# Gated attention block with routed experts on Trainium2: experts computed transposed, the selection spread by one matmul, the router on the uncentred residual

## The chip, the cores and the metric

The kernel runs on the 8 cores of one Trainium2 chip, each core with its own eighth of the rows of x and no exchange between cores. The metric is the device time in microseconds of the slowest core. Below, TensorE is PE in the profile (its weight loads PEld), VectorE is DVE, ScalarE is ACT, GpSimd is POOL, and SyncE is SP.

## The reference

The first half is a cross-attention with 16 heads of 64 over 512 context rows, one key and value head shared by all, beside a gated feed-forward of width 512. The second half, on which this change works, routes each row to 4 of 8 experts (the 4 best of those in the 2 best of 4 pairs) and adds a shared expert:

```python
x = x + tanh(g_xattn) * xattn(_layernorm(x), ctx)          # first half
x = x + tanh(g_ffn) * ffn(_layernorm(x))                   # second half
# ffn, H = 128, E = 8 experts of I = 64, N = 1024 rows (128 per core)
scores = sigmoid(x @ gate_w.T)
scores_c = scores + correction_bias
# the 2 groups (of 4, two experts each) with the greatest sums stay; the 4 best experts in them are chosen
topk_w = scores[topk] / (sum(scores[topk]) + 1e-20) * 2.5
g = einsum('nh,ehi->eni', x, Wg); u = einsum('nh,ehi->eni', x, Wu)
y = einsum('eni,eih->enh', silu(g) * u, Wd)
out = einsum('enh,ne->nh', y, cw) + silu(x @ Wg_s) * (x @ Wu_s) @ Wd_s
```

## The kernel before

Each engine has one hand-ordered stream of instructions in `flamingo_gated_moe`, and semaphores join them. A core holds 128 rows (one per partition), so every stage of the second half is one tile of 128 rows.

The first half loads the context, x and the weights, projects, and then runs eight units of two heads; a unit's exponentials (L501, L503) lie on ACT, the low halves of the split (L229) on POOL, the maxima (L665) on DVE, and scores and outputs on PE. It ends with the output projection into `b_w`: `block_output(range(0, u - 2))` is five float32 matmuls, then comes the transpose of the last unit (L355), a copy on ACT (`output_transposed`, L494), and three more matmuls, the last of which increments `w_done`. In this kernel every float32 matmul stands as two MATMUL records in the trace and every transpose as one.

The second half, called the tail below, then goes so. DVE forms the residual `x1` (L715) and `xc`, which is `x1` less its row mean (L717), and takes the variance (L719, L720). PE transposes `xc` (L440); ACT copies it to `xcT` (L560) and takes the square root of the variance (L562); DVE inverts it to `rstd2` (L722). PE multiplies `xcT` into the up weights of experts 0 to 3, the shared expert with the router's 8 columns, the gate weights of all experts, and the up weights of experts 4 to 7; the rows stay on partitions. ACT loads the table of the sigmoid (L564), makes the scores `sc` (L567), loads the table of Silu (L569), and makes `sg` in two halves (L573) and `ss` (L575). DVE ranks the scores in eight small steps (L732 to L742) and ends with the eight weights `sel` (L746). POOL multiplies the first half of `h` (L234), DVE the second (L751); DVE scales both by `sel` into `hc` (L758). Then four transposes on PE (L456), two copies on ACT (L579) and the down projection of four float32 matmuls with the shared expert's among them lead to `outt` (L770) and to the transfer that stores it. PE also runs matmuls on a tile of zeros, `warm`: 14 at the start, 4 after `w_done`, 10 after the expert matmuls.

`step` on DVE issues an instruction and waits for its own end; L239 is the helper `mm`, through which most matmuls go.

Of the kernel before, what the change touches and what calls it, by code (L numbers as in the profile page):

```python
# [17 lines left out]
def flamingo_gated_moe(nc, x, ctx_in, par, wq_d, wf1_d, wof2_d, wgus_d, wd_d, wds_d, out, dims):  # L18
# [29 lines left out]
    WARMUPS, WARMUPS_END, WARMUPS_ROUTE, WARM_ROWS = 14, 4, 10, 16  # L48

    with ExitStack() as stack:  # L50
# [70 lines left out]
        x1_sum = sb("x1_sum", [P, 1])  # L121
        stats2, mv2, std2, rstd2 = sb("stats2", [P, 6]), sb("mv2", [P, 2]), sb("std2", [P, 1]), sb("rstd2", [P, 1])
        xc = sb("xc", [P, DIM])
        xcT = sb("xcT", [P, P])
# [5 lines left out]
        sg, us, h = sb("sg", [P, E, I]), sb("us", [P, EP, I]), sb("h", [P, E, I])  # L130
        ss, hs = sb("ss", [P, I]), sb("hs", [P, I])
        hc = sb("hc", [P, E, I])
        hT = sb("hT", [P, EP, P])
        hsT = sb("hsT", [I, P])
# [28 lines left out]
        xc_ready, xcT_done, xcT_ready = sem("xc_ready"), sem("xcT_done"), sem("xcT_ready")  # L163
        rstd2_ready, sc_ready = sem("rstd2_ready"), sem("sc_ready")
        g_done, u_done, sh_done = sem("g_done"), sem("u_done"), sem("sh_done")
        ss_ready, us_ready, h_ready = sem("ss_ready"), sem("us_ready"), sem("h_ready")
        sg_ready, h_ready_dve = sem("sg_ready"), sem("h_ready_dve")
        hc_ready, hcT_done, hT_ready = sem("hc_ready"), sem("hcT_done"), sem("hT_ready")
        hs_ready, hsT_done, hsT_ready, so_done = sem("hs_ready"), sem("hsT_done"), sem("hsT_ready"), sem("so_done")
# [65 lines left out]

        @block.tensor
        def _(pe):
# [202 lines left out]
            nc.tensor.transpose(b_xc[:, 0:P], xc[:, :], ident[:, :]).then_inc(xcT_done, 1)  # L440
            pe.wait_ge(ld_g, 16)
            pe.wait_ge(xcT_ready, 1)
            UW = E * I // 2
            mm(b_u[0][:, 0:UW], xcT[:, :], wgus[:, E * I:E * I + UW]).then_inc(u_done, 1)
            mm(b_s[:, 0:2 * I + E], xcT[:, :], wgus[:, C_SHARED:C_ROUTER + E]).then_inc(sh_done, 1)
            mm(b_g, xcT[:, :], wgus[:, 0:E * I]).then_inc(g_done, 1)
            mm(b_u[1][:, 0:UW], xcT[:, :], wgus[:, E * I + UW:2 * E * I]).then_inc(u_done, 1)
            for _ in range(WARMUPS_ROUTE):
                mm(bX[0:WARM_ROWS, :], warm[:, :], warm[:, 0:1].broadcast_to([P, 512]))


            for half in range(2):
                pe.wait_ge(hc_ready, half + 1)
                for i in range(EP // 2):
                    e0 = half * EP + 2 * i
                    last = nc.tensor.transpose(b_hT[half][:, i * P:(i + 1) * P],  # L456
                                               hc[:, e0:e0 + 2, :].rearrange("p e i -> p (e i)"), ident[:, :])
                last.then_inc(hcT_done, 1)
            pe.wait_ge(hs_ready, 1)
            nc.tensor.transpose(b_hsT[0:I, 0:P], hs[:, :], ident[:, :]).then_inc(hsT_done, 1)  # L460
            pe.wait_ge(ld_d, 32)
            for p in range(EP):
                if p == 0:
                    pe.wait_ge(hT_ready, 1)
                elif p == EP // 2:

                    pe.wait_ge(us_ready, 1)
                    pe.wait_ge(hsT_ready, 1)
# [6 lines left out]
        def _(act):  # L475
# [85 lines left out]
            act.wait_ge(var_ready, len(NORMS) + 1)
            nc.scalar.activation(std2[:, :], mv2[:, 1:2], ACT.Sqrt, bias=eps[:, 0:1]).then_inc(std_ready, 1)  # L562

            nc.scalar.activation(idle[:, 1:2], eps[:, 0:1], ACT.Sigmoid)  # L564
            act.wait_ge(sh_done, 1)
# [5 lines left out]
            for half in range(2):  # L571
                es, cols = slice(half * EP, (half + 1) * EP), slice(half * EP * I, (half + 1) * EP * I)
                nc.scalar.activation(sg[:, es, :], b_g[:, cols].rearrange("p (e i) -> p e i", i=I), ACT.Silu,  # L573
                                     scale=rstd2[:, :]).then_inc(sg_ready, 1)
            nc.scalar.activation(ss[:, :], b_s[:, 0:I], ACT.Silu, scale=rstd2[:, :]).then_inc(ss_ready, 1)  # L575
            for half in range(2):
                act.wait_ge(hcT_done, half + 1)
                pp = slice(half * EP // 2, (half + 1) * EP // 2)
                nc.scalar.activation(hT[:, pp, :], b_hT[half][:, 0:EP // 2 * P].rearrange("p (k q) -> p k q", q=P),  # L579
                                     ACT.Copy).then_inc(hT_ready, 1)  # L580
            act.wait_ge(hsT_done, 1)
            nc.scalar.activation(hsT[:, :], b_hsT[0:I, 0:P], ACT.Copy).then_inc(hsT_ready, 1)

        @block.vector
        def _(dve):
# [163 lines left out]
            dve.wait_ge(u_done, 2)  # L749
            dve.wait_ge(sg_ready, 2)  # L750
            nc.vector.scalar_tensor_tensor(h[:, EP:E, :], b_u[1][:, 0:EP * I].rearrange("p (e i) -> p e i", i=I), rstd2[:, :],  # L751
                                           sg[:, EP:E, :], ALU.mult, ALU.mult).then_inc(h_ready_dve, 1)

            dve.wait_ge(chain, chosen)
# [73 lines left out]
```

## Time and profile before

| | |
|---|---|
| time, three runs | 55.29, 53.34 and 55.48 us (median 55.29) |
| the profiled execution's own time | 53.68 us |
| its span, slowest core (cores 50.3 to 51.9) | 51.9 us |
| outside the span | 53.68 - 51.9 = 1.78 us |
| busy: PE, ACT, DVE, POOL | 85%, 71%, 58%, 36% of the span |
| granted TensorE clock | 1.00 on every core |

The busy shares cover the whole span. The tail runs from about 39.8 us to the end, and in it the engines take turns.

### The profile page before, as it was taken

Reading aid. Unit: us, or ns where it says so; the run is one execution under the profiler, and the core shown is the slowest. Engines: PE = TensorE matmul, PEld = TensorE weight load, DVE = VectorE, ACT = ScalarE, POOL = GpSimd, SP = SyncE. Lnnn points to the kernel's source line nnn. Section 1 sums busy time; section 2 is a strip of 40 time slices with the busy share of each in tenths; the row PEclk is TensorE's granted clock in tenths of the full one; section 3 lists DMA queues with packets and bytes.
Section 4 is the critical chain, followed back from the end, with each engine's and each line's share of the span. In section 5 each row is a group of like instructions: output and inputs, shape, how many; then the busy total and the mean of one; then the engine's idle time right before and its main releaser. Section 6 shows DMA issues by size and latency. Waiting matters only on the chain.

```text
span 51.9 us, 1158 instructions; the slowest of 8 cores (50.3 to 51.9 us)
## 1 busy us (share of the span) xinstructions
PE 44.1 (85%) x417; PEld 29.6 (57%) x417; DVE 30.2 (58%) x86; ACT 37.0 (71%) x83; POOL 18.5 (36%) x29
## 2 busy tenths in 40 slices
PE   3999750798898999989999999999999789958910
PEld 0333130796677677647484858899997174406700
DVE  3109940059999998996474748635231645887220
ACT  0743870199999999999999999998862299936000
POOL 4700000000000859698979797944400000050000
PEclk9999999999999999999999999999999999999999
DMA  0499397999622300000000000000000000000001
GB/s 0 126 234 120 107 330 226 322 339 327 232 86 60 76 0 0 13 0 0 0 0 0 19 0 6 0 0 13 0 0 0 0 0 0 0 0 0 0 0 51
DMA packets 1685, 3.49 MB, mean 67 GB/s; under 512 B 208, under 2 KB 1040, under 8 KB 1680
## 3 DMA queue, kind: packets, MB, share of 16 engines
q1 hardware_dynamic: 1392, 3.25, 22.1%
q10 hardware_dynamic: 288, 0.17, 1.1%
q8 instruction: 3, 0.05, 0.4%
q14 instruction: 2, 0.02, 0.1%
HBM read 3.16 MB, written 0.07 MB: 62 GB/s over the span
## 4 chain that ended last, share of the span: by engine, by line
PE 45%; ACT 21%; DMA 15%; DVE 8%; issue 4%; SPq 2%; DVEq 0%
PE ps L239 19%; DMA wq<-in_wq 15%; PE ps L304 6%; ACT p L501 5%; ACT ph L503 5%; PE ps L293 5%; PE ps L341 3%; PE ps L339 3%; PE ps L343 3%; ACT L569 2%; DVE mx L665 2%; ACT qb L489 2%; PE ps L355 2%; PE ps L336 2%; DVE qa L657 2%
## 5 line engine op out<-in xcount | busy, mean ns | idle before, releaser
L229 POOL TENSOR_TENSOR pl<-p,ph 128x512 f16<-128x512 f32 x14 | 16.1, 1158 | 18.3 <-ACT ph L503 18.3
L665 DVE TENSOR_REDUCE mx<-ps 128x2 f16<-128x1024 f32 x8 | 9.8, 1222 | 2.3 <-PE ps L239 2.3
L501 ACT ACTIVATE p<-ps 128x512 f32<-128x512 f32 x16 | 9.7, 607 | 0.2
L239 PE MATMUL ps<-warm 128*16 128x512 f16 x28 | 8.4, 457 | 0.9 <-POOL warm L208 0.9
L503 ACT ACTIVATE ph<-ps 128x512 f16<-128x512 f32 x15 | 9.1, 608 | 0.0
L341 PE MATMUL ps<-vm,ph 128*128 128x64 f16 x60 | 6.4, 195 | 0.0
L304 PE MATMUL ps<-qb,kb 65*128 65x256 f16 x32 | 6.1, 272 | 0.3 <-ACT qb L489 0.2
L339 PE MATMUL ps<-vm,ph 128*128 128x65 f16 x60 | 6.3, 193 | 0.0
L343 PE MATMUL ps<-vm,pl 128*128 128x65 f16 x60 | 6.3, 192 | 0.0
L293 PE MATMUL ps<-qa,ka 128*128 128x256 f16 x32 | 6.1, 272 | 0.0
L239 PEld LDWEIGHTS ps<-warm 128*16 128x16 f16 x28 | 2.7, 103 | 5.6 <-issue 2.9
L339 PEld LDWEIGHTS ps<-vm,ph 128*128 128x128 f16 x60 | 5.7, 97 | 0.2
L341 PEld LDWEIGHTS ps<-vm,ph 128*128 128x128 f16 x60 | 5.6, 97 | 0.1
L343 PEld LDWEIGHTS ps<-vm,pl 128*128 128x128 f16 x60 | 5.6, 99 | 0.0
L657 DVE TENSOR_TENSOR qa<-ps,qa 64x384 f16<-64x384 f32 (+1 forms) x6 | 3.1, 511 | 3.2 <-ACT qa L484 3.1
L239 PE MATMUL ps<-ka,qa 128*128 128x512 f16 x16 | 4.8, 383 | 0.1
L484 ACT ACTIVATE qa<-ps 64x384 f16<-64x384 f32 (+1 forms) x6 | 2.7, 448 | 2.7 <-PE ps L239 2.6
L239 PE MATMUL ps<-xnT,wq 128*128 128x128 f32 x16 | 2.2, 281 | 2.3 <-DMA wq<-in_wq 2.3
L234 POOL TENSOR_TENSOR h<-sg,us 128x256 f32<-128x256 f32 x1 | 0.8, 767 | 8.5 <-ACT sg L573 8.5
L304 PEld LDWEIGHTS ps<-qb,kb 65*128 65x128 f16 x32 | 2.7, 97 | 1.7 <-issue 1.3
L293 PEld LDWEIGHTS ps<-qa,ka 128*128 128x128 f16 x32 | 2.7, 97 | 1.7
L239 PEld LDWEIGHTS ps<-xnT,wq 128*128 128x128 f32 x16 | 2.0, 191 | 2.6 <-DMA wq<-in_wq 2.5
(118 smaller groups left out, 75.2 us busy)
## 6 DMA issues: line engine op xcount, KB each, us to landing
wof<-in_wof SPq DMA_DIRECT2D x1, 768.0 KB, 10.8
wgus<-in_wgus SPq DMA_DIRECT2D x1, 580.0 KB, 11.7
wq<-in_wq SPq DMA_DIRECT2D x1, 512.0 KB, 7.7
wf<-in_wf SPq DMA_DIRECT2D x1, 512.0 KB, 8.6
cs<-in_ctx SPq DMA_DIRECT2D x2, 128.0 KB, 3.0
wd<-in_wd SPq DMA_DIRECT2D x1, 256.0 KB, 10.8
qb<-qa SPq DMA_DIRECT2D x2, 96.0 KB, 2.0
pars<-in_par ACTq DMA_DIRECT2D x1, 103.0 KB, 3.2
```

Of the source, the lines that this page charges most:

```text
L229: nc.gpsimd.tensor_tensor(pl[:, n % PSLOTS, :], p32[:, n % PSLOTS, :], ph[:, n % PSLOTS, :], ALU.subtract).then_inc(pl_ready, 1)
L239: return nc.tensor.matmul(o, l, r, start=start, stop=stop)
L293: nc.tensor.matmul(o[:, i * 2 * P:(i + 1) * 2 * P], ka[:, k0:k0 + P], qa[:, hs, :], start=(i == 0), stop=False, skip_group_check=True)
L304: last = nc.tensor.matmul(o[:, i * 2 * P:(i + 1) * 2 * P], kb[:, k0:k0 + P], qb[:, hs, :], start=False, stop=True, skip_group_check=True)
L339: nc.tensor.matmul(o[:, ones], ph[:, n % PSLOTS, c0:c0 + P], vm[:, t, 0:OW], start=first, stop=False, skip_group_check=True)
L341: nc.tensor.matmul(o[:, h * OW:h * OW + DH], ph[:, n % PSLOTS, c0:c0 + P], vm[:, t, OW:VW], start=False, stop=False, skip_group_check=True)
L343: last = nc.tensor.matmul(o[:, ones], pl[:, n % PSLOTS, c0:c0 + P], vm[:, t, 0:OW], start=False, stop=end, skip_group_check=True)
L484: last = nc.scalar.activation(qa[0:DH, 2 * a + h:2 * b:2, :], o[h * DH:(h + 1) * DH, :, :], ACT.Copy)
L501: last = nc.scalar.activation(p32[:, n % PSLOTS, :], bank_of(n), ACT.Exp, scale=SM_SCALE)
L503: last = nc.scalar.activation(ph[:, n % PSLOTS, :], bank_of(n), ACT.Exp, scale=SM_SCALE)
L657: last = nc.vector.tensor_tensor(qa[DH:P, hs, :], o[h * DH:(h + 1) * DH, :, :], qa[0:DH, hs, :], ALU.subtract)
L665: nc.vector.tensor_reduce(mx[:, hs], bM, AX_X, ALU.max).then_inc(mx_ready, 1)
```

## The change

The router's scores come from `x1` itself, transposed at once, times a weight from which the mean is taken out beforehand: one matmul of `centre` (the unit matrix less 1/128) with the router's 8 columns, `wr`, late in the first half, with its copy on ACT. The rest of the tail works on the normalised residual `xn2`, which POOL makes after it has also made `rstd2`, as the variance plus eps to the power -0.5. `xn2` is transposed and copied, and the expert matmuls take it as the moving operand with the weights stationary, so gates and ups come out transposed, and no transposes of `hc` follow. The weights are rearranged on the host so that each tile of 128 partitions holds 16 columns of each of the 8 experts; one pattern of weights over partitions then serves every tile. `sel` is written 16 times per expert (128 columns) and transposed by one matmul with the unit matrix, and its copy `selT` scales the ups. The square root, and with it one table load of ACT in the tail, is gone; the idle call that brought the table of the square root late in the first half now brings the sigmoid's. Of the zero matmuls, 2 of 4 stay after `w_done` and the 10 in the tail are dropped. `PAIRS` is 2 and `SPREAD` 16. The removed lines that the diff leaves out stand in the kernel above.

```diff
-    WARMUPS, WARMUPS_END, WARMUPS_ROUTE, WARM_ROWS = 14, 4, 10, 16
+    WARMUPS, WARMUPS_END, WARM_ROWS = 14, 2, 16
...
-        b_w, b_xc = bank[3], bank[6]
-        b_g, b_u, b_s = bank[0], [bank[5], bank[1]], bank[2]
-        b_hT, b_hsT = [bank[4], bank[7]], bank[6]
-        b_so, b_d = bank[5], bank[3]
+        b_w, b_x1, b_wr = bank[3], bank[6], bank[0]
+        b_r, b_xn = bank[2], bank[4]
+        b_g, b_u, b_gu = [bank[0], bank[7]], [bank[1], bank[4]], bank[5]
+        b_sel, b_so, b_d = bank[6], bank[2], bank[3]
...
+            nc.gpsimd.tensor_scalar(centre[:, :], ident[:, :], 1.0, 1.0 / DIM, ALU.mult, ALU.subtract).then_inc(centre_set, 1)
+            nc.gpsimd.memset(mhalf[:, :], -0.5).then_inc(mhalf_set, 1)
...
-            pool.wait_ge(us_ready, 1)
-            pool.wait_ge(sg_ready, 1)
-            nc.gpsimd.tensor_tensor(h[:, 0:EP, :], sg[:, 0:EP, :], us[:, :, :], ALU.mult).then_inc(h_ready, 1)
+            pool.wait_ge(mhalf_set, 1)
+            pool.wait_ge(var2_ready, 1)
+            nc.gpsimd.tensor_tensor(rstd2[:, :], var2[:, :], mhalf[:, :], ALU.pow).then_inc(rstd2_ready, 1)
+            pool.wait_ge(rstd2_ready, 1)
+            nc.gpsimd.tensor_scalar(xn2[:, :], x1[:, :], mv2[:, 0:1], rstd2[:, :], ALU.subtract, ALU.mult).then_inc(xn2_ready, 1)
...
+            pe.wait_ge(ld_g, 16)
+            pe.wait_ge(centre_set, 1)
+            mm(b_wr[:, 0:E], centre[:, :], wgus[:, C_ROUTER:C_ROUTER + E]).then_inc(wr_done, 1)
             transpose_output(u)
             block_output(range(u - 2, u))
             block_output([u]).then_inc(w_done, 1)
...
-            pe.wait_ge(xc_ready, 1)
...
+            pe.wait_ge(x1_ready, 1)
+            nc.tensor.transpose(b_x1[:, 0:P], x1[:, :], ident[:, :]).then_inc(x1T_done, 1)
+            pe.wait_ge(wr_ready, 1)
+            pe.wait_ge(x1T_ready, 1)
+            mm(b_r[:, 0:E], x1T[:, :], wr[:, :]).then_inc(r_done, 1)
+
+            pe.wait_ge(xn2_ready, 1)
+            nc.tensor.transpose(b_xn[:, 0:P], xn2[:, :], ident[:, :]).then_inc(xn2T_done, 1)
+            pe.wait_ge(xn2T_ready, 1)
+
+            def experts(half, part):
+                for k in range(PAIRS):
+                    w0 = part * E * I + (half * PAIRS + k) * P
+                    last = mm((b_g, b_u)[part][half][:, k * P:(k + 1) * P], wgus[:, w0:w0 + P], xn2T[:, :])
+                last.then_inc((g_done, u_done)[part], 1)
+
+            experts(0, 0)
+            experts(0, 1)
+            for part in range(2):
+                last = mm(b_gu[0:I, part * P:(part + 1) * P], wgus[:, C_SHARED + part * I:C_SHARED + (part + 1) * I], xn2T[:, :])
+            last.then_inc(gu_done, 1)
+            pe.wait_ge(sel_ready, 1)
+            mm(b_sel[:, 0:P], sel[:, 0:P], ident[:, :]).then_inc(sel_done, 1)
+            experts(1, 1)
+            experts(1, 0)
             pe.wait_ge(ld_d, 32)
             for p in range(EP):
-                if p == 0:
...
+                if p % 2 == 0:
+                    pe.wait_ge(hc_ready, p // 2 + 1)
+                if p == 2:
+                    pe.wait_ge(hs_ready, 1)
                     mm(b_so[:, 0:DIM], hsT[:, :], wds[:, :]).then_inc(so_done, 1)
-                    pe.wait_ge(hT_ready, 2)
-                last = mm(b_d[:, 0:DIM], hT[:, p, :], wd[:, p, :], start=(p == 0), stop=(p == EP - 1))
+                last = mm(b_d[:, 0:DIM], hcT[:, p, :], wd[:, p, :], start=(p == 0), stop=(p == EP - 1))
...
-            nc.scalar.activation(idle[:, 0:1], eps[:, 0:1], ACT.Sqrt)
+            nc.scalar.activation(idle[:, 0:1], eps[:, 0:1], ACT.Sigmoid)
             output_transposed(UNITS - 2)
+            act.wait_ge(wr_done, 1)
+            nc.scalar.activation(wr[:, :], b_wr[:, 0:E], ACT.Copy).then_inc(wr_ready, 1)
             output_transposed(UNITS - 1)
-            act.wait_ge(xcT_done, 1)
...
+            act.wait_ge(x1T_done, 1)
+            nc.scalar.activation(x1T[:, :], b_x1[:, 0:P], ACT.Copy).then_inc(x1T_ready, 1)
+            act.wait_ge(r_done, 1)
             act.wait_ge(rstd2_ready, 1)
-            nc.scalar.activation(sc[:, :], b_s[:, 2 * I:2 * I + E], ACT.Sigmoid, scale=rstd2[:, :]).then_inc(sc_ready, 1)
+            nc.scalar.activation(sc[:, :], b_r[:, 0:E], ACT.Sigmoid, scale=rstd2[:, :]).then_inc(sc_ready, 1)
+            act.wait_ge(xn2T_done, 1)
+            nc.scalar.activation(xn2T[:, :], b_xn[:, 0:P], ACT.Copy).then_inc(xn2T_ready, 1)
 
             nc.scalar.activation(idle[:, 2:3], eps[:, 0:1], ACT.Silu)
-            act.wait_ge(g_done, 1)
...
+            def gate_experts(half):
+                act.wait_ge(g_done, half + 1)
+                nc.scalar.activation(sgT[:, half * PAIRS:(half + 1) * PAIRS, :],
+                                     b_g[half][:, 0:PAIRS * P].rearrange("p (k q) -> p k q", q=P), ACT.Silu).then_inc(sg_ready, 1)
+
+            gate_experts(0)
+            act.wait_ge(gu_done, 1)
+            nc.scalar.activation(ssT[:, :], b_gu[0:I, 0:P], ACT.Silu).then_inc(ss_ready, 1)
+            act.wait_ge(sel_done, 1)
+            nc.scalar.activation(selT[:, :], b_sel[:, 0:P], ACT.Copy).then_inc(selT_ready, 1)
+            gate_experts(1)
...
-            step(nc.vector.scalar_tensor_tensor(x1[:, :], b_w[:, 0:DIM], tg[:, 0:1], xs[:, :], ALU.mult, ALU.add,
-                                                accum_out=x1_sum[:, :]))
-            nc.vector.scalar_tensor_tensor(xc[:, :], x1_sum[:, :].broadcast_to([P, DIM]), -1.0 / DIM, x1[:, :], ALU.mult,
-                                           ALU.add).then_inc(xc_ready, 1)
+            nc.vector.scalar_tensor_tensor(x1[:, :], b_w[:, 0:DIM], tg[:, 0:1], xs[:, :], ALU.mult, ALU.add).then_inc(x1_ready, 1)
+            dve.wait_ge(x1_ready, 1)
             step(nc.vector.bn_stats(stats2[:, :], x1[:, :]))
-            nc.vector.bn_aggr(mv2[:, :], stats2[:, :]).then_inc(var_ready, 1)
...
+            step(nc.vector.bn_aggr(mv2[:, :], stats2[:, :]))
+            nc.vector.tensor_scalar(var2[:, :], mv2[:, 1:2], EPS, None, ALU.add).then_inc(var2_ready, 1)
...
-            chosen = mark(nc.vector.scalar_tensor_tensor(sel[:, 0:E], rank[:, :], float(TOPK), sc[:, :], ALU.is_lt, ALU.mult))
...
+            nc.vector.scalar_tensor_tensor(sel[:, 0:P].rearrange("p (e r) -> p e r", e=E),
+                                           rank[:, :].unsqueeze(2).broadcast_to([P, E, SPREAD]), float(TOPK),
+                                           sc[:, :].unsqueeze(2).broadcast_to([P, E, SPREAD]), ALU.is_lt,
+                                           ALU.mult).then_inc(sel_ready, 1)
+
+            dve.wait_ge(sel_ready, 1)
+            step(nc.vector.tensor_reduce(wsum[:, :], sel[:, 0:P + 1:SPREAD], AX_X, ALU.add))
             step(nc.vector.reciprocal(wsum[:, :], wsum[:, :]))
             scaled = mark(nc.vector.tensor_scalar(routed_scale[:, :], wsum[:, :], ROUTE_SCALE, tg[:, 1:2], ALU.mult, ALU.mult))
+            dve.wait_ge(ss_ready, 1)
+            nc.vector.tensor_tensor(hsT[:, :], b_gu[0:I, P:2 * P], ssT[:, :], ALU.mult).then_inc(hs_ready, 1)
+            dve.wait_ge(selT_ready, 1)
+            for half in range(2):
+                pp = slice(half * PAIRS, (half + 1) * PAIRS)
+                dve.wait_ge(u_done, half + 1)
+                nc.vector.tensor_tensor(hT[:, pp, :], b_u[half][:, 0:PAIRS * P].rearrange("p (k q) -> p k q", q=P),
+                                        selT[:, :].unsqueeze(1).broadcast_to([P, PAIRS, P]), ALU.mult).then_inc(h_step, 1)
+                dve.wait_ge(h_step, half + 1)
+                dve.wait_ge(sg_ready, half + 1)
+                nc.vector.tensor_tensor(hcT[:, pp, :], hT[:, pp, :], sgT[:, pp, :], ALU.mult).then_inc(hc_ready, 1)
...
-        return np.asarray(a).transpose(1, 0, 2).reshape(DIM, -1)
+        return np.asarray(a).reshape(E, DIM, -1, P // E).transpose(1, 2, 0, 3).reshape(DIM, -1)
...
-        "wd": rows(Wd.reshape(E * I, DIM)),
+        "wd": rows(Wd.reshape(E, -1, P // E, DIM).transpose(1, 0, 2, 3).reshape(E * I, DIM)),
```

## Rows read from the trace of the kernel before

**Rows 1.** The chain that ended last, in order of time: start us, us, what.
```profile
41.73 1.07 issue
```
**Rows 2.** Timeline of core 5, PE from 36 us: start us, us, engine, line.
```profile
36.14 1.03 PE L336 MATMUL ps<-v,p 128*128 128x65 f32 x8
37.52 1.28 PE L239 MATMUL ps<-wof,oT 128*128 128x128 f32 x10
38.75 1.02 PE L239 MATMUL ps<-wof,oT 128*128 128x128 f32 x6
...
40.66 0.33 PE L440 MATMUL ps<-ident,xc 128*128 128x128 f32 x1
...
48.32 0.48 PE L239 MATMUL ps<-wds,hsT 64*128 64x128 f32 x2
...
48.74 0.71 PE L239 MATMUL ps<-wd,hT 128*128 128x128 f32 x4
```
**Rows 3.** Timeline of core 5, DVE and ACT from the residual to the scores.
```profile
39.80 0.35 DVE L715 SCALAR_TENSOR_TENSOR x<-ps,tg,xs 128x128 f32<-128x128 f32 x1 [1.73 <-PE ps L239]
...
40.41 0.28 DVE L719 BATCH_NORM_STATS2 stats<-x 128x6 f32<-128x128 f32 x1
...
40.73 0.18 DVE L720 BATCH_NORM_AGGREGATE mv<-stats 128x2 f32<-128x6 f32 x1
41.03 0.28 ACT L560 ACTIVATE xcT<-ps 128x128 f32<-128x128 f32 x1 [1.80 <-PE ps L440]
...
41.51 1.28 ACT L564 ACT_TABLE_LOAD   x1
...
42.91 0.25 ACT L567 ACTIVATE sc<-ps,rstd 128x8 f32<-128x8 f32 x1
```
**Rows 4.** Timeline of core 5, DVE, first and last of the routing steps.
```profile
43.19 0.17 DVE L739 TENSOR_TENSOR scc<-sc,pars 128x8 f32<-128x8 f32 x1 [0.48 <-ACT sc L567]
...
45.19 0.74 DVE L746 SCALAR_TENSOR_TENSOR sel<-rank,sc 128x8 f32<-128x8 f32 x1
```
**Rows 5.** Timeline of core 5, the second table load and the experts' elementwise work.
```profile
43.18 1.28 ACT L569 ACT_TABLE_LOAD   x1
...
44.58 0.82 ACT L573 ACTIVATE sg<-ps,rstd 128x256 f32<-128x256 f32 x2
...
45.29 0.31 ACT L575 ACTIVATE ss<-ps,rstd 128x64 f32<-128x64 f32 x1
45.85 0.47 DVE L751 SCALAR_TENSOR_TENSOR h<-ps,rstd,sg 128x256 f32<-128x256 f32 x1
46.24 0.74 DVE L758 TENSOR_TENSOR hc<-h,sel 128x256 f32<-128x256 f32 x2
...
47.18 0.72 ACT L579 ACTIVATE hT<-ps 128x256 f32<-128x256 f32 x2 [1.58 <-PE ps L456]
...
49.54 0.35 DVE L770 SCALAR_TENSOR_TENSOR outt<-ps,routed_scale,base 128x128 f32<-128x128 f32 x1 [0.35 <-PE ps L239]
```
**Rows 6.** POOL's groups by line and shape: busy us, mean ns, idle before.
```profile
L229 POOL TENSOR_TENSOR pl<-p,ph 128x512 f16<-128x512 f32 x14 | 16.1, 1157 | 18.1 <-ACT ph L503 18.1
L234 POOL TENSOR_TENSOR h<-sg,us 128x256 f32<-128x256 f32 x1 | 0.7, 724 | 8.5 <-ACT sg L573 8.5
L213 POOL TENSOR_SCALAR_AFFINE_SELECT ident<-ident 128x128 f32<-128x128 f32 x1 | 0.3, 292 | 0.2 <-POOL ident L210 0.2
...
L217 POOL MEMSET eps<- 128x1 f32 x1 | 0.1, 98 | 0.0
```
**Rows 7.** Timeline of core 0, where POOL and DVE meet.
```profile
45.36 0.76 POOL L234 TENSOR_TENSOR h<-sg,us 128x256 f32<-128x256 f32 x1 [8.48 <-ACT sg L573]
45.37 0.17 DVE L746 SCALAR_TENSOR_TENSOR sel<-rank,sc 128x8 f32<-128x8 f32 x1
```
**Rows 8.** Timeline of core 5, PE: zero matmuls at either end, one idle gap.
```profile
0.90 5.40 PE L239 MATMUL ps<-warm 128*16 128x512 f16 x14 [0.90 <-POOL warm L208]
...
9.24 0.71 PE L239 MATMUL ps<-xnT,wq 128*128 128x128 f32 x4 [2.25 <-DMA wq<-in_wq]
...
43.57 2.34 PE L239 MATMUL ps<-warm 128*16 128x512 f16 x10
```

More of the change, by code:

```diff
@@ L31, in flamingo_gated_moe @@
     EP = E // 2
+    PAIRS = EP // 2
+    SPREAD = P // E
     OW = DH + 1
@@ L120, in flamingo_gated_moe @@
         x1 = sb("x1", [P, DIM])
[L121 to L124, printed above, removed]
+        stats2, mv2, var2, rstd2 = sb("stats2", [P, 6]), sb("mv2", [P, 2]), sb("var2", [P, 1]), sb("rstd2", [P, 1])
+        xn2 = sb("xn2", [P, DIM])
+        x1T, xn2T = sb("x1T", [P, P]), sb("xn2T", [P, P])
+        centre, wr = sb("centre", [P, P]), sb("wr", [P, E])
         sc, scc, choice = sb("sc", [P, E]), sb("scc", [P, E]), sb("choice", [P, E])
@@ L127, in flamingo_gated_moe @@
         diff_g, diff = sb("diff_g", [P, NG, NG]), sb("diff", [P, E, E])
-        sel = sb("sel", [P, E + 1])
+        sel, selT = sb("sel", [P, P + 1]), sb("selT", [P, P])
         wsum, routed_scale = sb("wsum", [P, 1]), sb("routed_scale", [P, 1])
[L130 to L134, printed above, removed]
+        sgT, hT = sb("sgT", [P, EP, P]), sb("hT", [P, EP, P])
+        hcT = sb("hcT", [P, EP, P])
+        ssT, hsT = sb("ssT", [I, P]), sb("hsT", [I, P])
+        mhalf = sb("mhalf", [P, 1])
         base = sb("base", [P, DIM])
@@ L162, in flamingo_gated_moe @@
         w_done = sem("w_done")
[L163 to L169, printed above, removed]
+        x1_ready, x1T_done, x1T_ready = sem("x1_ready"), sem("x1T_done"), sem("x1T_ready")
+        centre_set, wr_done, wr_ready = sem("centre_set"), sem("wr_done"), sem("wr_ready")
+        mhalf_set = sem("mhalf_set")
+        var2_ready, rstd2_ready, xn2_ready = sem("var2_ready"), sem("rstd2_ready"), sem("xn2_ready")
+        xn2T_done, xn2T_ready = sem("xn2T_done"), sem("xn2T_ready")
+        r_done, sc_ready, sel_ready, sel_done = sem("r_done"), sem("sc_ready"), sem("sel_ready"), sem("sel_done")
+        g_done, u_done, gu_done, selT_ready = sem("g_done"), sem("u_done"), sem("gu_done"), sem("selT_ready")
+        sg_ready, ss_ready, h_step = sem("sg_ready"), sem("ss_ready"), sem("h_step")
+        hc_ready, hs_ready, so_done = sem("hc_ready"), sem("hs_ready"), sem("so_done")
         d_done, out_ready, stored = sem("d_done"), sem("out_ready"), sem("stored")
@@ L436, in _ @@
                 mm(bX[0:WARM_ROWS, :], warm[:, :], warm[:, 0:1].broadcast_to([P, 512]))
-            pe.wait_ge(xc_ready, 1)
[L440 to L458, printed above, removed]
@@ L459, in _ @@
-            pe.wait_ge(hs_ready, 1)
-            nc.tensor.transpose(b_hsT[0:I, 0:P], hs[:, :], ident[:, :]).then_inc(hsT_done, 1)
+            pe.wait_ge(x1_ready, 1)
[5 more added lines that the diff above has]
+            nc.tensor.transpose(b_xn[:, 0:P], xn2[:, :], ident[:, :]).then_inc(xn2T_done, 1)
@@ L461, in _ @@
+            last.then_inc(gu_done, 1)
[3 more added lines that the diff above has]
+            experts(1, 0)
             pe.wait_ge(ld_d, 32)
             for p in range(EP):
-                if p == 0:
[L464 to L468, printed above, removed]
+                if p % 2 == 0:
+                    pe.wait_ge(hc_ready, p // 2 + 1)
+                if p == 2:
+                    pe.wait_ge(hs_ready, 1)
@@ L554, in _ @@
                     output_transposed(u - 2)
-            nc.scalar.activation(idle[:, 0:1], eps[:, 0:1], ACT.Sqrt)
+            nc.scalar.activation(idle[:, 0:1], eps[:, 0:1], ACT.Sigmoid)
             output_transposed(UNITS - 2)
+            act.wait_ge(wr_done, 1)
+            nc.scalar.activation(wr[:, :], b_wr[:, 0:E], ACT.Copy).then_inc(wr_ready, 1)
             output_transposed(UNITS - 1)
-            act.wait_ge(xcT_done, 1)
-            nc.scalar.activation(xcT[:, :], b_xc[:, 0:P], ACT.Copy).then_inc(xcT_ready, 1)
@@ L561, in _ @@
[L561 to L565, printed above, removed]
+            act.wait_ge(x1T_done, 1)
+            nc.scalar.activation(x1T[:, :], b_x1[:, 0:P], ACT.Copy).then_inc(x1T_ready, 1)
+            act.wait_ge(r_done, 1)
             act.wait_ge(rstd2_ready, 1)
-            nc.scalar.activation(sc[:, :], b_s[:, 2 * I:2 * I + E], ACT.Sigmoid, scale=rstd2[:, :]).then_inc(sc_ready, 1)
+            nc.scalar.activation(sc[:, :], b_r[:, 0:E], ACT.Sigmoid, scale=rstd2[:, :]).then_inc(sc_ready, 1)
@@ L569, in _ @@
+            act.wait_ge(xn2T_done, 1)
+            nc.scalar.activation(xn2T[:, :], b_xn[:, 0:P], ACT.Copy).then_inc(xn2T_ready, 1)
             nc.scalar.activation(idle[:, 2:3], eps[:, 0:1], ACT.Silu)
-            act.wait_ge(g_done, 1)
[L571 to L582, printed above, removed]
+            def gate_experts(half):
+                act.wait_ge(g_done, half + 1)
+                nc.scalar.activation(sgT[:, half * PAIRS:(half + 1) * PAIRS, :],
+                                     b_g[half][:, 0:PAIRS * P].rearrange("p (k q) -> p k q", q=P), ACT.Silu).then_inc(sg_ready, 1)
@@ L601, in _ @@
             nc.vector.memset(kb[DH:OW, :], -1.0)
-            nc.vector.memset(sel[:, E:E + 1], 1e-20)
+            nc.vector.memset(sel[:, P:P + 1], 1e-20)
             def statistics(i):
@@ L745, in _ @@
             ranks(rank[:, :], choice[:, :], diff[:, :, :], E)
-            chosen = mark(nc.vector.scalar_tensor_tensor(sel[:, 0:E], rank[:, :], float(TOPK), sc[:, :], ALU.is_lt, ALU.mult))
[L749 to L754, printed above, removed]
@@ L755, in _ @@
-            for half in range(2):
-                dve.wait_ge((h_ready, h_ready_dve)[half], 1)
-                es = slice(half * EP, (half + 1) * EP)
-                nc.vector.tensor_tensor(hc[:, es, :], h[:, es, :], sel[:, es].unsqueeze(2).broadcast_to([P, EP, I]),
-                                        ALU.mult).then_inc(hc_ready, 1)
-            dve.wait_ge(ss_ready, 1)
-            nc.vector.scalar_tensor_tensor(hs[:, :], b_s[:, I:2 * I], rstd2[:, :], ss[:, :], ALU.mult, ALU.mult).then_inc(hs_ready, 1)
@@ L762, in _ @@
-            step(nc.vector.tensor_reduce(wsum[:, :], sel[:, :], AX_X, ALU.add))
+            nc.vector.scalar_tensor_tensor(sel[:, 0:P].rearrange("p (e r) -> p e r", e=E),
[3 more added lines that the diff above has]
+            dve.wait_ge(sel_ready, 1)
```

6 lines of the change are left out of this document (removed).

## The prediction

> **What bounds the kernel now.** The busy shares say PE 85%, but they mix two programs. I read the chain that ended last first. Up to 39.8 us it is nearly all PE, with matmuls behind each other; behind that point it changes engine at almost every piece, and its longest piece is 1.07 us of "issue" [rows 1], which is no wait for data: it lies inside ACT's load of the sigmoid table at L564, 1.28 us [rows 3]. So I read the tail from the timeline, engine by engine, and asked at each step who comes last. In order: `x1` at 39.80, `xcT` at 41.03, table load at 41.51, scores at 42.91 [rows 3], eight routing steps from 43.19 to the start of `sel` at 45.19 [rows 4], then `h`, `hc`, transposes, copies [rows 5], the down projection [rows 2], and `outt` at 49.54 [rows 5]. The tail is a relay in which each handover counts in full, and 2% of the time, 1.07 us, is less than one table load. That is also about what a measurement of this kernel can tell from no change.
>
> **The sum.** Its axis is core 5's before, with span 51.9 and own time 53.68. I walk the new tail forward, first as if `w_done` came when it does now, then add the delay.
>
> **Variance to xn2.** `x1` ends at 40.15. `xc` is gone, so the statistics start after it: 0.28 from 40.18, the aggregate 0.18 [rows 3] from 40.50, and one more small DVE step for `var2`, 0.17 like L739 [rows 4], to 40.88 with 0.03 between steps. Now POOL. A handover to it takes about 0.14 (the first half of L573, which began at 44.58 and takes near 0.46, released L234 at 45.18) [rows 5, 7]. The power on one column has no row. Bounds: 0.10 (a memset of one column) and 0.72 (the product of 256 columns) [rows 6]. L234 and L229 give (1157-724)/256 = 1.7 ns a column over a fixed 0.29, which is also the 0.29 of L213. I take 0.40: fixed part and some arithmetic, nearest to L213. `rstd2` stands at 41.42. POOL waits for itself, 0.2 (idle ahead of L213), and makes `xn2`, 128 columns with one tensor input: bounds 0.29 and 0.29 + 128 x 1.7 ns = 0.51, taken 0.40 [rows 6]. It ends at 42.02.
>
> **To the gates.** Transpose 0.08 later with 0.33 as L440 [rows 2], to 42.43; copy 0.28 as L560 [rows 3], to 42.75. The Silu load starts at 42.78; from load to first gate is 44.58 - 43.18 = 1.40 [rows 5], so 44.18. The six expert and shared matmuls that these gates need are 12 records at 0.11 each (ten took 1.28, about 0.3 of it the last one's own) [rows 2]: 1.3 us from 42.9 to 44.2, the gate's four done by 43.6. They hide under the load; without that cover they would cost up to 1.3. Then `ssT` 0.35 later (the step from one 0.4 half to the next operation in the pair of L573) [rows 5], and `selT` some 0.27 after it, 44.80 to 45.08.
>
> **The other branch.** The transpose of `x1` starts at 40.24 (two zero matmuls less in the way), copy to 40.89, router matmul to about 41.44. The score waits for `rstd2` as well, 41.42, so it starts at 41.52 and ends at 41.77. Before it was 42.91 to 43.16 [rows 3]: 1.39 us earlier: here the dropped square root and sigmoid load are seen. ACT could take Sigmoid at once because its table came at the end of the first half, where the square root's came before, at the same cost. The routing steps take 2.00 from the first to `sel` [rows 4]: 41.80 to 43.80. `sel` is now 128 columns wide, 0.3 in place of 0.17 (core 0) [rows 7], then one matmul of two records, 0.4: 44.58. This branch is early by 0.2 at `selT`. Of the new waits two have work behind them: PE's for `sel` holds back the second half's experts, and ACT's for `rstd2` the copy of `xn2` and the Silu load; by the sum neither comes first (44.1 against 44.2; 41.5 against 42.4).
>
> One detail can eat this slack. On core 5 `sel` took 0.74, on core 0 0.17, and each time POOL's product of the first half of `h` began within 0.01 us of it [rows 4, 5, 7]: whichever came first was not held. Now `scc` (two inputs in SBUF) would start at 41.80 while POOL makes `xn2` until 42.02, so 0.2 is at stake, less the slack: nothing. With `xn2` at its upper bound it is 0.1. The Trainium skill says the same in "SBUF — State Buffer", section "Who interferes with whom": a VectorE instruction with two SBUF inputs and a GpSimd instruction that reads SBUF exclude each other for the whole instruction, by order of issue. By that rule, the trace agrees (0.74 against 0.17) and the sum stays.
>
> **To the end.** DVE then has four operations: two of PSUM against SBUF (0.47 as L751) and two within SBUF (a pair takes 0.74, so one 0.41 and the next 0.33 behind it) [rows 5]. `hT` starts at 45.12, `hcT` at 45.62, second `hT` 45.95, second `hcT` 46.45 to 46.86. The second half's gates and ups are four matmuls (0.9 us) behind the `sel` matmul and the gate copy ends near 45.5: hidden. `hsT` and the three `wsum` steps lie ahead of `hT` on DVE, in its wait for `selT`; they might push it 0.05. PE starts 0.08 later: shared, then two down matmuls, six records, 5 x 0.11 + 0.38 = 0.93 (the four at 48.74 took 0.71) [rows 2], to 47.87. `outt` starts 0.1 later, 47.97, against 49.54 [rows 5]. `base` lies beside the last four records as now. So the tail gains 1.57. Gone from the path are four transposes and two copies, in their place `sel`'s matmul and copy, beside the load.
>
> **What it costs ahead of w_done.** The `wr` matmul stands between five output matmuls and the last transpose on PE, which has no gap there: two records. Eight columns have no row; the nearest, 65 columns, takes 1.03 for eight records, so 0.11 each [rows 2]: 0.22. Lower bound nothing (if PE were waiting anyway, which the ten unbroken records speak against), upper 0.26. Its copy on ACT stands ahead of the last `oT` copy, for which the last matmul waits: 0.2 of ACT work in the 0.1 to 0.13 between matmul and transpose, so 0.08 more. Together 0.30, range 0 to 0.45. `centre` and `mhalf` are made on POOL at 2.5 us, before its first work at about 16 us; nothing is queued behind them. The rearranged weights are the same bytes in the same transfers: nothing.
>
> Gain 1.57 - 0.30 = 1.27. Span 50.6, own time 52.4. The three runs before lie at 53.34 to 55.48, and the profiled one is 1.61 below their median; the same gain on 55.29 gives the **54.0** of the forecast, and either level is possible for the runs to come.
>
> **Rivals.**
> 1. *POOL is dear.* Both POOL operations stand in series, and nothing else runs. At 0.72 each, 0.64 is lost, gain 0.6; at L229's 1.16 each, 1.5 is lost and the change breaks even (+0.25). For it: a power is more than a subtraction, and the tail has no slack there. Against: one column only, and a fixed 0.29 in all four rows. Around 54.7; 22%.
> 2. *The clock falls; slower.* The ten zero matmuls are dropped, and from about 40.5 to 42.9 PE has only two transposes and the router matmul. The granted clock stands at 1.00 everywhere, so I read spacings: the ten zero matmuls at 43.57 come every (2.34-0.38)/9 = 0.22 us, 2.4 GHz for 512 columns; the fourteen at the start average 5.40/14 = 0.39, mostly the 1.2 GHz level [rows 8]. After a gap of 2.25 us the four records at 9.24 took 0.71, exactly as the four at 48.74 [rows 2, 8]: one such gap did not lower it. If it falls by 42.9, records cost 0.22 and the cover of the load is too short: the twelve end at 45.6, `sel`'s matmul at 46.2 and its copy at 46.5, the second half's eight records at 47.8, its gates at 48.4, the last `hcT` at 48.85, six records of PE at 50.5, `outt` at 50.6, with the 0.30 50.9 against 49.54. 1.3 slower, 56.6; 12%. Decides: whether PE is at 2.4 GHz when `xn2T` arrives. The Trainium skill states in "TensorE: Matmul & The Clock Gate", section "What's actually happening", that the array's clock is gated to half unless recent activity releases it; the row at 9.24 shows a gap that did not trigger it.
> 3. *POOL is cheap.* Power 0.10, `xn2` 0.29: the gates come 0.4 sooner, but the score still waits for the router's matmul (41.44), so `selT` comes only 0.2 sooner; 53.8; 9%.
> 4. *It doesn't do what it says.* If Copy could not run under the sigmoid's table, ACT would load around `x1T`, `sc` and `xn2T`, two more loads, 2.6 us, on the path: 1.3 slower, 56.6. The copies of `oT` and `hT` under other tables had no load between, against it; 3%.
>
> The forecast (gain 0.9 to 1.7) has 54%, some 40 of it above 1.07. Faster by over 2%: 40 + 9 = 48%, rounded down for run-to-run doubt. Slower: rival 2 and 4, 15%. Within 2%: the rest, 37%. The range reaches from 53.34 less 1.6 (the cheap case with half of the 0.30 saved), 51.7, to 55.5, the highest run with POOL dear; 2 and 4 fall outside.
>
> **What would show it.** In the profile after: one ACT_TABLE_LOAD behind `w_done` and it lies between `xn2T` and `sgT`; the score starts near 41.8; POOL's power and `xn2` near 0.4 each; expert records every 0.11; `selT` right behind `ssT` and not later; `outt` near 48.3. Most likely wrong are the power and the handovers to and from POOL, which have one row each; the next is the clock.

## The result and the profile after

Four runs of the changed kernel took 54.37 to 56.71 us (median 54.95), those of the kernel before 53.18 to 55.48 (median 54.31). The ratio is **1.023, 95% interval 1.017 to 1.029: slower**, where faster was forecast; the interval lies above 1 on the whole, but whether the loss is over 2% stays open. The ratio leaves out executions in which one die ran slower than the other or which took over 1.5% more than the fastest, and so compares 54.37 and 54.61 with 53.18 and 53.34; the medians of all four runs are only 1.2% apart. The cores' own differences stay in, and these turn out to be the result.

First, the spans and mean granted clocks of the cores in the profiled execution (55.29 us; span 53.5):

```profile
core 0: 49.8 us, clock 1.000
core 1: 50.7 us, clock 1.000
core 2: 53.5 us, clock 0.933
core 3: 52.8 us, clock 0.926
core 4: 52.4 us, clock 0.967
core 5: 52.1 us, clock 0.927
core 6: 51.0 us, clock 1.000
core 7: 51.3 us, clock 0.967
```

Before, all eight stood at 1.000. Cores reach the tail at different times (38.3 to 40.0 us), so I compare the tail alone, from the start of `x1` to the start of `outt`. In the kernel before it takes 9.55 or 9.56 us on six cores and 9.73 or 9.74 on the two where `sel` was held [rows 3 to 5, 7]. After, the three cores at 1.000 take 8.92 each, 4 and 7 take 10.31 and 10.32, and 2, 3 and 5 take 11.24 to 11.39. The change does shorten the tail, by 0.64, but on five cores a lower clock then adds 1.4 to 2.5 us.

The timeline of core 0 after, which kept its clock; it answers to [rows 2 to 6]:

```profile
38.58 0.35 DVE L725 SCALAR_TENSOR_TENSOR x<-ps,tg,xs 128x128 f32<-128x128 f32 x1 [1.90 <-PE ps L248]
...
39.81 0.57 POOL L241 TENSOR_TENSOR rstd<-var,mhalf 128x1 f32<-128x1 f32 x1 [4.50 <-DVE var L729]
40.47 0.27 ACT L577 ACTIVATE sc<-ps,rstd 128x8 f32<-128x8 f32 x1 [0.83 <-POOL rstd L241]
40.48 0.81 POOL L243 TENSOR_SCALAR xn<-x,mv,rstd 128x128 f32<-128x128 f32 x1
...
41.34 0.33 PE L458 MATMUL ps<-ident,xn 128*128 128x128 f32 x1 [1.19 <-POOL xn L243]
...
42.00 1.28 ACT L581 ACT_TABLE_LOAD   x1
...
42.04 1.74 PE L248 MATMUL ps<-xn2T,wgus 128*128 128x128 f32 x12 [0.37 <-ACT xn2T L579]
...
43.41 0.36 ACT L584 ACTIVATE sgT<-ps 128x256 f32<-128x256 f32 x1
...
43.71 0.49 PE L248 MATMUL ps<-ident,sel 128*128 128x128 f32 x2
43.81 0.27 ACT L589 ACTIVATE ssT<-ps 64x128 f32<-64x128 f32 x1
...
44.23 0.28 ACT L591 ACTIVATE selT<-ps 128x128 f32<-128x128 f32 x1
...
47.50 0.35 DVE L773 SCALAR_TENSOR_TENSOR outt<-ps,routed_scale,base 128x128 f32<-128x128 f32 x1 [0.36 <-PE ps L248]
```

And of core 2, the slowest:

```profile
43.38 3.12 PE L248 MATMUL ps<-xn2T,wgus 128*128 128x128 f32 x12 [0.37 <-ACT xn2T L579]
...
46.42 0.80 PE L248 MATMUL ps<-ident,sel 128*128 128x128 f32 x2
...
47.02 1.91 PE L248 MATMUL ps<-xn2T,wgus 128*128 128x128 f32 x8
...
48.72 1.07 PE L248 MATMUL ps<-wd,hcT 128*128 128x128 f32 x4
```

The same twelve records take 3.12 us against 1.74. They no longer fit under the table load, and everything that hangs on them moves. Core 2 by stretches (us, PE busy (x), granted clock):

```profile
40.00:41.00 1.00, 0.67 (x3) 1.00 0.00 0
41.00:42.00 1.00, 0.36 (x2) 1.00 0.00 0
42.00:43.00 1.00, 0.32 (x1) 0.94 0.00 0
43.00:44.00 1.00, 0.63 (x4) 0.50 0.00 0
```

PE is busy a third of the time from 41 to 43 us, and just before 43 the granted clock goes to 0.50, the 1.2 GHz level. Core 7 fell as well, but by its `sel` matmul (0.49 us) it was back at 2.4 GHz (granted clock 0.95 from 45 to 46 us), hence 10.32; core 2 stayed low up to the first down matmuls. On core 0, where PE does the same work 1.3 us earlier, the clock did not fall (same columns):

```profile
40.00:41.00 1.00, 0.15 (x2) 1.00 0.00 0
41.00:42.00 1.00, 0.33 (x1) 1.00 0.00 0
```

What decides which cores fall is not shown. Below, "the gap" is PE's wait between the router's matmul and the transpose of `xn2`, 1.19 us, and a core execution is one core in one run.

### The profile page after: what moved, and what is told of

Its sections match the earlier page's. It is cut to its first block, busy times and chain, and to the rows that moved or that the text cites. A ratio compares the mean times of both kernels' runs of the same rounds, so it can differ in the third digit from the quotient of the medians.

```text
span 53.5 us, 1161 instructions; the slowest of 8 cores (49.8 to 53.5 us)
## 1 busy us (share of the span) xinstructions
PE 45.1 (84%) x419; PEld 32.6 (61%) x419; DVE 30.2 (56%) x84; ACT 35.2 (66%) x80; POOL 19.8 (37%) x32
## 4 chain that ended last, share of the span: by engine, by line
PE 50%; ACT 16%; DMA 14%; DVE 9%; issue 2%; POOLq 2%; SPq 2%; POOL 1%; DVEq 0%
PE ps L248 26%; DMA wq<-in_wq 14%; PE ps L313 6%; ACT p L513 5%; ACT ph L515 5%; PE ps L302 4%; PE ps L350 3%; PE ps L348 3%; PE ps L352 3%; DVE mx L675 2%; ACT qb L501 2%; PE ps L364 2%; POOLq L52 2%; PE ps L345 2%; DVE qa L667 2%
## 5 line engine op out<-in xcount | busy, mean ns | idle before, releaser
L248 PE MATMUL ps<-warm 128*16 128x512 f16 x16 | 6.0, 544 | 0.9 <-POOL warm L212 0.9
L248 PE MATMUL ps<-xn2T,wgus 128*128 128x128 f32 (+1 forms) x20 | 5.0, 432 | 0.4 <-ACT xn2T L579 0.4
L248 PEld LDWEIGHTS ps<-xn2T,wgus 128*128 128x128 f32 (+1 forms) x20 | 4.3, 308 | 0.8 <-ACT xn2T L579 0.6
L248 PEld LDWEIGHTS ps<-warm 128*16 128x16 f16 x16 | 1.8, 119 | 4.2 <-issue 3.1
```

Source lines behind the costliest of these rows:

```text
L248: return nc.tensor.matmul(o, l, r, start=start, stop=stop)
```

## The experiments

**Five zero matmuls in the gap.** Behind the router's matmul:

```diff
             mm(b_r[:, 0:E], x1T[:, :], wr[:, :]).then_inc(r_done, 1)
+            for _ in range(5):
+                mm(bX[0:WARM_ROWS, :], warm[:, :], warm[:, 0:1].broadcast_to([P, 512]))
```

> The changed kernel with five matmuls on the tile of zeros put on TensorE between the router's matmul and the transpose of xn2, 1.1 us of work in a gap of about 1.2 us; nothing else is changed. Theory A (the clock fell because TensorE had too little to do between w_done and the expert matmuls): all eight cores keep a granted clock of 1.00, every core's tail from the start of x1 to the start of outt takes the 8.9 us of the three cores of the changed kernel that kept their clock, and the time comes out 0.5 to 1.5% below the kernel before. Theory B (the clock fell for a reason that is not in this gap: the chip's load, or the many small waits behind it): some cores still show 0.93 to 0.97 and tails of 10.3 to 11.4 us, and the time stays about 2% above.

Measured: 52.39 to 53.16 us, ratio to the kernel before 0.989 (0.978 to 1.000); every tail 8.92 or 8.93. The lowest mean clock of any core in four runs is 0.983, and where I looked, on cores 2 and 5, the loss lies behind 48 us, when PE has ended. PE on core 5:

```profile
40.53 0.36 PE L248 MATMUL ps<-wr,x1T 128*128 128x8 f32 x2 [0.46 <-ACT x1T L576]
40.82 1.25 PE L248 MATMUL ps<-warm 128*16 128x512 f16 x5
42.08 0.33 PE L460 MATMUL ps<-ident,xn 128*128 128x128 f32 x1
```

Work that computes nothing turns 2.3% slower into about 1.1% faster, with an interval that just reaches 1. Theory A holds, B falls.

**Two in the gap; and four behind w_done.** The same line with 2, and the changed kernel with `WARMUPS_END` at 4.

> The changed kernel with two matmuls of zeros in the gap instead of five: 0.43 of its 1.2 us filled. Theory A: between the changed kernel (five of eight cores fell) and five zeros (none): one to four cores fall. Theory B, which the first four runs speak against: no pattern with the number. Cores that keep 1.00 have tails of 8.9 us.

> The changed kernel with four matmuls of zeros behind w_done, as the kernel before has them, in place of two: the activity of TensorE lasts 0.44 us longer, and the gap ahead of xn2 stays 1.2 us. It tells which of the dropped zeros matter. Theory A1 (what counts is how little TensorE does between w_done and the experts as a whole): fewer than five of eight cores fall. Theory A2 (the gap next to xn2 alone counts): as many as in the changed kernel, about five of eight, fall, with tails of 10.3 to 11.4 us. Cores at 1.00 stay at 8.9 us, or up to 0.3 more if the transpose of x1 waits for the zeros.

Measured, one profile each, in runs of 54.19 to 54.37 us and of 54.20 and 54.99 (the kernel before beside them: median 53.63): with two zeros in the gap four of eight cores fell (10.29 to 11.39; the others 8.92 or 8.93), and 11 of 24 over its three runs. With four behind `w_done` five of eight tails fell in the profile (10.30 to 11.40), and 12 of 16 core executions in two runs, against 24 of 32 for the change (a core execution counts as fallen at a mean clock under 0.975 over the span, so falls ahead of the tail count too: core 2 in the profile with four zeros behind `w_done` stood at 0.967 with a tail of 8.93). So the zeros dropped behind `w_done` did not show, A2 over A1, and the share of fallen cores goes down as the gap fills: 24 of 32, 11 of 24, 0 of 32. Runs are few; the order is plain, the shares are not exact. Cores that kept the clock in the tail took 8.92 or 8.93 in both kernels.

**xn2 on VectorE.** The power stays on POOL:

```diff
-            pool.wait_ge(rstd2_ready, 1)
-            nc.gpsimd.tensor_scalar(xn2[:, :], x1[:, :], mv2[:, 0:1], rstd2[:, :], ALU.subtract, ALU.mult).then_inc(xn2_ready, 1)
...
+            dve.wait_ge(rstd2_ready, 1)
+            nc.vector.tensor_scalar(xn2[:, :], x1[:, :], mv2[:, 0:1], rstd2[:, :], ALU.subtract, ALU.mult).then_inc(xn2_ready, 1)
```

> The changed kernel with xn2 made by VectorE (one instruction, about 0.34 us, in its wait for the scores) where GpSimd took 0.81 us; the power stays on GpSimd. Theory A (idle TensorE): the transpose of xn2 comes 0.5 us sooner, the gap ahead of the experts shrinks from 1.2 to 0.7 us, fewer cores lose their clock or none; tails of 8.4 us on cores at 1.00, time 0 to 1.5% below the kernel before. Theory B: as many cores fall as in the changed kernel, and only the 0.5 us is won.

> Both together: xn2 on VectorE, and three matmuls of zeros in the shorter gap. Theory A: all cores at 1.00, tails of 8.4 us, about 2 to 2.5% below the kernel before. Theory B: some cores still fall, and the time is within 1% of the kernel before.

Measured: alone, ratio 0.9985 (0.989 to 1.008), tails 8.40 or 8.41 where the clock held and 9.77 to 9.81 where it fell, 58 of 88 core executions in eleven runs. The shorter gap (0.67 us idle against 1.19) still costs the clock about as often; "fewer cores" was too hopeful. With three zeros: 51.90 to 53.36, ratio 0.977 (0.967 to 0.987), every tail of the profile 8.41 or 8.42. Not every run was free of falls: one core stood at 0.950 in the run of 53.36, and two at 0.951 and 0.953 in one of 53.90 when the same kernel was measured again (below). Where these three of 64 fell, no profile shows. Core 0 of the profile:

```profile
40.20 0.57 POOL L241 TENSOR_TENSOR rstd<-var,mhalf 128x1 f32<-128x1 f32 x1 [4.51 <-DVE var L729]
40.47 0.82 PE L246 MATMUL ps<-warm 128*16 128x512 f16 x3
40.81 0.35 DVE L731 TENSOR_SCALAR xn<-x,mv,rstd 128x128 f32<-128x128 f32 x1 [0.76 <-POOL rstd L241]
```

0.35 us for the step that POOL did in 0.81, in a wait that DVE had anyway: `scc` starts 2.20 us behind the start of `x1`, against 2.19 in the changed kernel.

**The kernel before without its ten zeros.**

```diff
-            for _ in range(WARMUPS_ROUTE):
-                mm(bX[0:WARM_ROWS, :], warm[:, :], warm[:, 0:1].broadcast_to([P, 512]))
```

> The kernel before without the ten matmuls of zeros behind the expert matmuls (3.1 us then lie idle on TensorE up to the transposes of hc); the four behind w_done stay. Theory A: some cores or all lose their clock there, and the four transposes and five down matmuls run at half speed, so up to 1 us or 2% slower than the kernel before. Theory B (the zero matmuls did nothing for the clock): granted clock 1.00 everywhere and no change of time.

Measured: 54.31 to 56.31, median 54.79 against 53.92; no interval came of it. Tails 10.02 to 11.32 where 9.56 or 9.74 was, and every core of every run fell (32 of 32). Core 1, PE, then by stretches:

```profile
45.52 1.12 PE L454 MATMUL ps<-ident,hc 128*128 128x128 f32 x4 [3.07 <-DVE hc L756]
...
46.77 1.20 PE L239 MATMUL ps<-wd,hT 128*128 128x128 f32 x4
```

```profile
43.00:44.00 1.00, 0.00 (x0) 1.00 0.00 0
44.00:45.00 1.00, 0.00 (x0) 0.87 0.00 0
45.00:46.00 1.00, 0.48 (x3) 0.50 0.00 0
```

3.07 us of nothing, and the four down records of 0.68 to 0.71 [rows 2] take 1.20. So its ten zeros saved the kernel before 0.3 to 1.8 us of tail, core by core. Here core 0, which took 10.02, had also fallen in the first half (below).

**One part alone.** In the kernel before, the power on POOL replaces square root and inverse, and the early idle call brings the sigmoid's table:

```diff
+            nc.gpsimd.tensor_tensor(rstd2[:, :], var2[:, :], mhalf[:, :], ALU.pow).then_inc(rstd2_ready, 1)
...
-            nc.scalar.activation(idle[:, 0:1], eps[:, 0:1], ACT.Sqrt)
+            nc.scalar.activation(idle[:, 0:1], eps[:, 0:1], ACT.Sigmoid)
...
-            nc.scalar.activation(std2[:, :], mv2[:, 1:2], ACT.Sqrt, bias=eps[:, 0:1]).then_inc(std_ready, 1)
-
-            nc.scalar.activation(idle[:, 1:2], eps[:, 0:1], ACT.Sigmoid)
```

> The kernel before with one part of the change alone: the standard deviation's inverse as a power on GpSimd (0.57 us as the changed kernel shows), no square root, the sigmoid's table loaded late in the first half, one table load in the tail; experts, xc, router and all fourteen zeros as before. If the dropped table load is what the change gains, the scores start 1.0 us sooner, all cores keep 1.00 and tails go from 9.56 to about 8.6 us, 1.5 to 2% faster: as much as or more than the whole change with its clock kept (8.92). If the gain is in the transposed experts instead, the tail stays above 9.2 us and the time within 1%.

> The version with xn2 on VectorE and three zeros in the gap, on the same chip as the previous kernel, to compare the two: tails of 8.4 us on all cores against about 8.6, so the two within 0.5% of each other and both about 2% faster than the kernel before. If the transposed experts are worth nothing once the table load is gone, this version is no faster than the previous one.

Measured: ratio 0.989 (0.981 to 0.998), tails 9.05 to 9.06, or 9.23 to 9.25 where `sel` was held. That is 0.50 off 9.56 and 9.74, not 1.0. On core 0 the score waits for PE now:

```profile
40.10 0.55 POOL L237 TENSOR_TENSOR rstd<-var,mhalf 128x1 f32<-128x1 f32 x1 [4.54 <-DVE var L723]
...
41.25 0.27 ACT L569 ACTIVATE sc<-ps,rstd 128x8 f32<-128x8 f32 x1 [1.08 <-PE ps L245]
```

The router's columns ride in a matmul behind the first ups, which hid under the table load before. So 0.50 is what dropping the square root with its load is worth alone. The whole change with its clock kept wins 0.64 in the tail and gives 0.17 back ahead of it (DVE's wait for `x1` 1.90 against 1.73 [rows 3]), 0.47: transposed experts and the uncentred router added nothing as written, with `xn2` on POOL. With `xn2` on DVE and the gap filled the gain is 1.15 less 0.17. Measured beside this kernel on one chip, that version has a ratio of 0.978 (0.971 to 0.985) against 0.989, so about half of its gain is the dropped load's. The two intervals overlap, so the other half rests on the tails more than on the times.

**The early gap.** Early in the first half PE waits for the query weights `wq`. Of 34 runs of the kernel before on the two chips of these experiments, 18 had a core under 0.975, 24 cores of 272. Four of these 24 are cores 4 to 7 of a single run, at 0.83 to 0.86, and no trace tells where they fell. The other 20 are single cores or pairs, 19 at 0.968 and one at 0.938. Three profiles have a core that fell in the first half: core 4 of the last kernel, core 2 of the one with four zeros behind `w_done` and core 0 of the one without the ten zeros. PE on core 4 of the last kernel, the one with the power alone, also at 0.968, whose `x1` came at 41.10 us where the others had 38.55 to 39.50, and by stretches:

```profile
9.25 1.18 PE L245 MATMUL ps<-xnT,wq 128*128 128x128 f32 x4 [2.00 <-DMA wq<-in_wq]
```

```profile
8.00:9.00 1.00, 0.00 (x0) 1.00 1.01 295
9.00:10.00 1.00, 0.75 (x3) 0.66 1.01 381
10.00:12.00 2.00, 2.00 (x7) 0.50 1.04 326
```

This is the gap at 9.24 of [rows 8], the row on which my case against rival 2 stood; there the four records took 0.71. In the same trace cores 0 and 6 waited 2.44 and 2.25 us and held as well; core 0:

```profile
9.43 0.71 PE L239 MATMUL ps<-xnT,wq 128*128 128x128 f32 x4 [2.44 <-DMA wq<-in_wq]
```

Over the kept profiles, 14 cores waited 1.89 us or more here; three fell, 1.15 to 1.23 us for the four records, and no core with a shorter wait did. Four zeros ahead of that wait, in the kernel before and in the version with `xn2` on DVE and three zeros:

```diff
             transpose_ctx(1)
+            for _ in range(4):
+                mm(bO[0:WARM_ROWS, :], warm[:, :], warm[:, 0:1].broadcast_to([P, 512]))
             project_queries(0)
```

> The kernel before with four matmuls of zeros more, behind the context transposes, where TensorE waits 0.9 to 2.3 us for the query weights. In some executions of the kernel before one core shows a clock of 0.968 and 1.5 to 2 us more span, and in one profile such a core fell at 9.6 us, just behind this gap. Theory A (idleness there too): cores at 0.968 no longer occur, the fastest time is unchanged (within 0.5%), since the zeros lie in the gap, and the spread of the runs narrows. Theory B (these falls have another cause): they occur as often as in the kernel before.

> The version with xn2 on VectorE and three zeros in the tail's gap, with the same four zeros in the early gap. Theory A: tails of 8.4 us on all cores, no core at 0.95 or 0.97, times 51.9 to 52.4 in every run, about 2.2% below the kernel before. Theory B: single cores still fall early in some run, with 1.5 to 2 us on top.

Measured: before with four zeros, ten runs of 53.17 to 54.00, no core under 0.975 (0 of 80), where the kernel before beside it had 10 of 112, in 9 of 14 runs. The medians are 53.63 and 54.48. The ratio of 1.000 (0.994 to 1.007) compares runs of either kernel without such a core, and says that the zeros cost nothing. The best version with them: 52.19 to 52.72, 0 of 32, tails 8.41 or 8.42, ratio **0.975 (0.964 to 0.986)**; against the 3 of 64 without them its 0 of 32 proves nothing. PE on its core 0; 1.08 us are left of the gap, and 1.71 on core 2:

```profile
6.88 1.04 PE L246 MATMUL ps<-warm 128*16 128x512 f16 x4
9.00 0.71 PE L246 MATMUL ps<-xnT,wq 128*128 128x128 f32 x4 [1.08 <-DMA wq<-in_wq]
```

**xn2 without company.** The kernel with five zeros, and a wait on DVE:

```diff
+            dve.wait_ge(xn2_ready, 1)
             dve.wait_ge(sc_ready, 1)
```

> The changed kernel with the five zeros in the gap, and VectorE waits for xn2 ahead of its first routing step, so that none of its instructions runs beside GpSimd's xn2 (three did, within 0.81 us). If GpSimd was held by VectorE's steps with two inputs, xn2 now takes 0.3 to 0.5 us. If 0.81 us is its own price, it stays, and the routing starts 0.5 us later.

Measured, one profile: 0.80 or 0.81 on all eight cores, so it is POOL's own price. The three runs took 52.52 (the profiled one), 55.56 and 55.74 us, the kernel before beside them 55.63, so the times settle nothing. Core 0:

```profile
41.39 0.81 POOL L243 TENSOR_SCALAR xn<-x,mv,rstd 128x128 f32<-128x128 f32 x1
42.23 0.17 DVE L744 TENSOR_TENSOR scc<-sc,pars 128x8 f32<-128x8 f32 x1 [1.66 <-POOL xn L243]
```

Tails stay 8.92 or 8.93, with `scc` 2.75 us behind the start of `x1` in place of 2.19: the routing branch had half a microsecond to spare.

## Why the prediction was wrong

The direction was wrong: faster at 48%, and rival 2, the clock, at 12%, came true. 54.95 lies in the range, but only because the range was laid over two levels of the runs before.

**The step that failed** is the one that hides twelve records "under the load". I gave its price without the cover, up to 1.3 us, and then took the cover for safe. On core 2 they took 3.12 instead of 1.74, and the `sel` matmul behind them began 3.04 after them, not 1.67. What convinced me was one row: after a gap of 2.25 us four records took 0.71. The other cores of that trace would not have warned me, as two more had such a gap and held. But it was one execution: the same row in another took 1.18 after 2.00 us. And I took the drop as one event for the whole chip; with eight cores the slowest counts, and 24 of 32 fell, so nearly each execution has one. Rival 2's own sum held fairly well: 10.8 us of tail reckoned (39.80 to 50.6), 11.24 to 11.39 measured on the cores that stayed low; its 56.6 for the time was too high against 54.95, since it was added to 55.29, and the four runs of the kernel before had a median of 54.31. The rule that I named beside it, from the Trainium skill's "TensorE: Matmul & The Clock Gate", section "What's actually happening", is what the trace then showed on core 2: 0.50 just before 43 us, after a stretch of little work.

**Terms of the sum,** on core 0, where the clock held. Offsets from the start of `x1`, reckoned and measured: POOL starts 1.22, 1.23. The power 0.40, **0.57**. `xn2` 0.40, **0.81**, above even the upper bound of 0.51; POOL's wait for itself 0.20, 0.10. Gate 4.38, 4.83. `selT` 5.00, 5.65: beside POOL's 0.5, the `sel` matmul (43.71 to 44.20) ended after `ssT` (44.08), since the twelve records ahead of it came to their end only then: it began 1.67 after the first of them, where 0.11 a record had given 1.3. `sel` itself was ready at 43.05, 0.66 before its matmul began: the branch that I had 0.2 early had more to spare, and PE's queue order held it. From `selT` to `outt` 3.17, 3.27. The tail 8.17, 8.92. I set it against core 5's 9.74, which has the held `sel` in it: gain 1.57 reckoned, 0.82 measured by that, 0.64 by the other six cores. Ahead of `w_done`: 0.30 reckoned, 0.17 measured.

So rival 1 also came true in part: POOL dearer by 0.58. With the clock kept the change is about 1% faster, as the five zeros show (0.978 to 1.000), so the forecast of over 2% would have been missed even then.

**Right:** one table load in the tail and no load around the copies (rival 4); `scc` cost nothing. But it was not held at all: 0.17 us from 40.77 on core 0, while POOL's `xn2` ran from 40.48 to 41.29, and `xn2` took the same 0.81 with nothing beside it. The rule of the Trainium skill's "SBUF — State Buffer", section "Who interferes with whom", asks for a wait there; this pair shows none, and the measurement decides. For `sel` beside POOL's product the 0.74 came back in the kernels of the old form. What sets the two pairs apart was not tried.

## What to carry to other kernels

A relay between engines leaves TensorE idle, and what the clock then costs falls on the next matmuls, not on the gap: before matmuls are dropped from a quiet stretch, ask what else TensorE does ahead of each burst that is on the path. One trace in which such a gap left the clock alone proves little, since cores and executions differ: here even all eight cores of it held. Take the mean granted clock of every core over several runs, and count those that fell. And an elementwise step of 128 columns belongs on VectorE if VectorE is waiting anyway: 0.35 against 0.81 us here.

## What was not expected of the hardware

Much of the spread of the kernel before is the same fall of the clock in its early gap: on one chip 10 of 112 core executions fell without the four zeros there, in 9 of 14 runs, and none of 80 with them. GpSimd takes 0.81 us for a two-step operation with two per-partition scalars on 128 columns, more than for a product of 256 columns (0.72) [rows 6]. The held `sel` costs 0.18 at the end of the tail (9.74 against 9.56) for its 0.57.
